# Expert-choice layers: small slot products dealt between the large ones, constant products during the choice

**Profile.** The page is one execution under the profiler, slowest core; times in us unless marked ns, Lnnn a source line. Parts: engine busy times, 40 slices in busy tenths (PEclk is TensorE's granted clock), DMA queues, the critical chain, the costliest instruction groups (busy, mean ns, idle before and its releaser), DMA issues. The chain is left out here.

```text
span 710.9 us, 10199 instructions; the slowest of 8 cores (701.8 to 710.9 us)
## 1 busy us (share of the span) xinstructions
PE 565.2 (79%) x3504; PEld 459.4 (65%) x3504; DVE 526.7 (74%) x1135; ACT 366.0 (51%) x558; POOL 202.4 (28%) x164
## 2 busy tenths in 40 slices
PE   2049977999950799298999987899996739899996
PEld 2039965777630699276777765788874626677774
DVE  3794867677637478669999967766748778999984
ACT  2335723666620465356666642566652325765663
POOL 3663634010011056322572205000004332233310
PEclk9998978999975689679999999999997958999999
DMA  5600000110000000252211000010100023112001
GB/s 168 157 22 2 2 0 16 30 30 21 13 0 0 1 1 2 59 128 61 61 31 31 0 1 12 22 29 23 24 2 0 1 59 90 30 31 59 1 1 30
DMA packets 29177, 22.26 MB, mean 31 GB/s; under 512 B 3807, under 2 KB 25331, under 8 KB 29126
## 3 DMA queue, kind: packets, MB, share of 16 engines
q1 hardware_dynamic: 29126, 21.61, 11.8%
HBM read 17.41 MB, written 0.52 MB: 25 GB/s over the span
## 5 line engine op out<-in xcount | busy, mean ns | idle before, releaser
L729 DVE CUSTOM_DVE_ANT_0 ec_sums<-ec_ps_s,k_within 128x256 f32<-128x256 f32 x128 | 48.2, 421 | 21.9 <-PE ec_ps_s L857 21.8
L600 DVE TENSOR_TENSOR fe_hl<-fe_h,fe_hh 128x1024 fp32r<-128x1024 f32 x36 | 55.7, 1589 | 7.7 <-ACT fe_hh L565 7.3
L600 DVE TENSOR_TENSOR de_hl<-de_h,de_hh 128x1024 fp32r<-128x1024 f32 x36 | 55.6, 1586 | 7.8 <-ACT de_hh L565 7.5
L723 DVE TENSOR_REDUCE b_mx<-b_ps_s 128x2 f32<-128x512 f32 x64 | 43.2, 688 | 20.4 <-PE b_ps_s L857 20.3
L565 ACT ACTIVATE fe_hh<-fe_h 128x1024 fp32r<-128x1024 f32 x36 | 37.2, 1057 | 36.6 <-DVE fe_h L595 22.8
L565 ACT ACTIVATE de_hh<-de_h 128x1024 fp32r<-128x1024 f32 x36 | 37.1, 1056 | 36.7 <-DVE de_h L595 19.7
L1018 ACT ACTIVATE ec_pT<-ec_ps_t 128x512 f32<-128x512 f32 x64 | 38.1, 598 | 29.2 <-PE ec_ps_t L879 28.0
L1018 ACT ACTIVATE b_pT<-b_ps_t 128x512 f32<-128x512 f32 x64 | 37.8, 596 | 21.6 <-PE b_ps_t L870 20.9
L595 DVE TENSOR_TENSOR fe_h<-fe_h,fe_ps_g 128x1024 f32<-128x1024 f32 x36 | 42.2, 1212 | 1.9 <-PE fe_ps_g L520 1.9
L595 DVE TENSOR_TENSOR de_h<-de_h,de_ps_g 128x1024 f32<-128x1024 f32 x36 | 42.2, 1212 | 1.9 <-PE de_ps_g L520 1.9
L870 PE MATMUL b_ps_t<-b_qm,b_kz 128*128 128x256 f32 x128 | 36.4, 320 | 3.3 <-DVE b_qm L737 2.0
(11 more groups left out here) (513 smaller groups left out, 1788.5 us busy)
## 6 DMA issues: line engine op xcount, KB each, us to landing
w_raw<-in_L_ffn_w SPq DMA_DIRECT2D x16, 256.0 KB, 3.5
d_raw<-in_L_ffn_routed_up SPq DMA_DIRECT2D x8, 256.0 KB, 3.0
d_raw<-in_L_ffn_routed_down SPq DMA_DIRECT2D x8, 256.0 KB, 3.9
f_raw<-in_L_ffn_routed_up SPq DMA_DIRECT2D x8, 256.0 KB, 2.8
f_raw<-in_L_ffn_routed_down SPq DMA_DIRECT2D x8, 256.0 KB, 3.4
b_kz<-b_ks SPq DMA_DIRECT2D x28, 64.0 KB, 2.0
ec_kz<-ec_ks SPq DMA_DIRECT2D x28, 64.0 KB, 2.1
k_va<-in_c_sel SPq DMA_DIRECT2D x2, 512.0 KB
```

What stands on the lines that cost most here:

```text
L600: dve.tensor_tensor(hl[m % 2][:, HALVES[half], :], h[m % 2][:, HALVES[half], :], hh[m % 2][:, HALVES[half], :].bitcast(F32), ALU.subtract) ...
L723: ins = dve.tensor_reduce(mx[:, u, :], ps_s[:, head % 2, :, :], AX.X, ALU.max)
L729: ins = dve.tensor_tensor_reduce(sums[:, head % 2, c, :], ps_s[:, head % 2, c, :], dist["within"][:, c, :], 1.0, LOWEST, ALU.add, ALU.max, ...
```

**Timings so far.**

| what | before |
| --- | --- |
| median of 3 runs | 712.2 us (711.08 to 713.27) |
| the profiled execution | 712.69 us |
| its span, slowest core | 710.9 us |
| spans of the 8 cores | 701.8 to 710.9 us |
| TensorE busy | 565.2 us (79%) |
| VectorE busy | 526.7 us (74%) |
| ScalarE busy | 366.0 us (51%) |
| GpSimd busy | 202.4 us (28%) |
| mean granted TensorE clock, all cores | 0.906 to 0.918 |

**Computes.**

```python
def _L0_ffn_ref(x, router_w, w1, b1, w2, b2):
    ...
    capacity = max(1, int(Sz * CAP_FACTOR / E) + 1)                  # 65 of 256 tokens, 8 experts
    scores = softmax(einsum('bsd,ed->bse', x, router_w), axis=-1)
    gate_vals, sel_idx = top_k(swapaxes(scores, 1, 2), capacity)
    tokens = x[b_idx, sel_idx]
    h = gelu(einsum('becd,edh->bech', tokens, w1) + b1, approximate=False)
    y = einsum('bech,ehd->becd', h, w2) + b2
    gated = y * gate_vals[..., None]
    return zeros_like(x).at[b_idx, sel_idx].add(gated)

x = x + 0.5 * _L0_ffn_ref(_layernorm(x), ...)        # layer "a"
x = x + _L0_attn_ref(_layernorm(x), W_qkv)           # layer "b"
x = x + 0.5 * _L0_ffn_ref(_layernorm(x), ...)        # layer "c"
x = x + 0.5 * _L1_ffn_ref(_layernorm(x), ...)        # layer "d", top-2 of 8 experts
x = x + _L1_attn_ref(_layernorm(x), ...)             # "ec", "em"
x = x + 0.5 * _L1_ffn_ref(_layernorm(x), ...)        # layer "f"
```

**Change tried.** The slot products are dealt out: three pairs of them behind each of the four parts of `up(0)` and `up(1)`, and behind the first three of `down(0)`. VectorE stores them in step 1, behind `store_y(0)`, and makes its first `spread` after `rest_of_h(1)`. In layer "c" alone (`warm_up=True`), TensorE gets products of 512 constant columns whose results nobody reads: 42 behind the transposes ahead of the choice, 10 behind those after it, and 4 at the head of the experts' block.

```diff
@@ -278,7 +278,7 @@
     chain(dve.tensor_tensor(gate, key[:, :, :], lg[:, :, :], ALU.mult))
 
 
-def gates_expert_choice(nc, tag, T, ahead):
+def gates_expert_choice(nc, tag, T, ahead, warm_up=False):
 
 
 
@@ -297,6 +297,7 @@
         cnt = n.sb("cnt", [ROWS, NG, 2])
         ps = n.ps("ps", [ROWS, NG, SEQ])
         ps_g, ps_c = (n.ps(k, [P, NG, CH, ROWS]) for k in ("ps_g", "ps_c"))
+        idle = n.ps("idle", [P, 512])
         s_c, s_in, s_out, s_p, s_tp = (n.sem(k) for k in ("chain", "shifted", "exp_done", "probs", "turned"))
         s_g, s_back = n.sem("gates_rows"), n.sem("turned_back")
         s_hi = n.sem("xn_hi")
@@ -331,12 +332,16 @@
                     ins = pe.transpose(ps[:, g, c * P:(c + 1) * P],
                                        by_chunk[:, c, g * GB:(g + 1) * GB, :].rearrange("p b e -> p (b e)"), ident[:, :])
             ins.then_inc(s_tp, 1)
+            if warm_up:
+                keep_warm(pe, T, idle[:, :], 42)
             pe.wait_ge(s_g, 1)
             for g in range(NG):
                 for c in range(CH):
                     pe.transpose(ps_g[:, g, c, :], wk[:, g, c * P:(c + 1) * P], ident[0:ROWS, 0:ROWS])
                     ins = pe.transpose(ps_c[:, g, c, :], cum[:, g, c * P:(c + 1) * P], ident[0:ROWS, 0:ROWS])
             ins.then_inc(s_back, 1)
+            if warm_up:
+                keep_warm(pe, T, idle[:, :], 10)
 
         @block.vector
         def _(dve):
@@ -1275,7 +1280,7 @@
                         second(u - 1)
 
 
-def chosen_ffn(nc, tag, T, W, split_here, pool_first=None):
+def chosen_ffn(nc, tag, T, W, split_here, pool_first=None, warm_up=False):
 
 
 
@@ -1370,13 +1375,15 @@
             store_chosen(dve, BATCH - 1, 1)
             dve.wait_ge(s_tg, 1)
             dve.tensor_tensor(tg[:, :, :, 2], gates[:, :, :], tg[:, :, :, 1].bitcast(F32), ALU.subtract).then_inc(s_tg, 1)
-            dve.wait_ge(s_slot, 1)
-            by_slot = ps_t[0:CAP, :, :].rearrange("p b d -> p (b d)")[:, 0:BATCH * E * 4].rearrange("p (k f) -> p k f", f=4)
-            dve.tensor_copy(tg_sum[:, 0, :], by_slot[:, :, 0]).then_inc(s_sum, 1)
-            dve.tensor_copy(tg_sum[:, 1, :], by_slot[:, :, 1]).then_inc(s_sum, 1)
-            dve.wait_ge(s_sum, 2)
-            dve.tensor_tensor(tg_sum[:, 1, :], by_slot[:, :, 2], tg_sum[:, 1, :], ALU.add).then_inc(s_sum, 1)
-            dve.wait_ge(s_sum, 3)
+
+            def store_slots():
+                dve.wait_ge(s_slot, 1)
+                by_slot = ps_t[0:CAP, :, :].rearrange("p b d -> p (b d)")[:, 0:BATCH * E * 4].rearrange("p (k f) -> p k f", f=4)
+                dve.tensor_copy(tg_sum[:, 0, :], by_slot[:, :, 0]).then_inc(s_sum, 1)
+                dve.tensor_copy(tg_sum[:, 1, :], by_slot[:, :, 1]).then_inc(s_sum, 1)
+                dve.wait_ge(s_sum, 2)
+                dve.tensor_tensor(tg_sum[:, 1, :], by_slot[:, :, 2], tg_sum[:, 1, :], ALU.add).then_inc(s_sum, 1)
+                dve.wait_ge(s_sum, 3)
 
             def store_y(e):
                 dve.wait_ge(s_y, e + 1)
@@ -1408,7 +1415,13 @@
                     rest_of_y(step - 3)
                 if 2 <= step <= E + 1:
                     gate(step - 2)
-                if 1 <= step <= E:
+                if step == 1:
+                    store_y(0)
+                    store_slots()
+                    rest_of_h(1)
+                    spread_tokens(dve, 0, range(BATCH // 2), s_spread[0])
+                    continue
+                if 2 <= step <= E:
                     spread_tokens(dve, step - 1, range(BATCH // 2), s_spread[0])
                     store_y(step - 1)
                 if step < E:
@@ -1421,6 +1434,8 @@
         @block.tensor
         def _(pe):
             by_slot = ps_t[0:CAP, :, :].rearrange("p b d -> p (b d)")[:, 0:BATCH * E * 4].rearrange("p (b e f) -> p b e f", e=E, f=4)
+            if warm_up:
+                keep_warm(pe, T, ps_h[:, 0, :], 4)
             for b in range(BATCH):
                 pe.wait_ge(s_at, b + 1)
                 if b >= 2:
@@ -1446,7 +1461,10 @@
                         pe.wait_ge(s_gelu[half], e)
                     for c in range(2 * half, 2 * half + 2):
                         ins = three(pe, ps_h[:, c, 0:NW], weights(e), (slice(None), 0, slice(c * P, (c + 1) * P)), tokens, True, True)
-                    ins.then_inc(s_up[half], 1)
+                        if c == 2 * half + 1:
+                            ins.then_inc(s_up[half], 1)
+                        if e < 2:
+                            turn_slots(3)
 
             def down(e):
                 pe.wait_ge(s_hh, e + 1)
@@ -1456,11 +1474,13 @@
                 for c in range(FC):
                     ins = three(pe, ps_y[:, 0:NW], weights(e), (slice(None), 1, slice(c * D, (c + 1) * D)),
                                 (hh[:, e % 2, c, :], hl[:, e % 2, c, :]), c == 0, c == FC - 1)
+                    if e == 0 and c < FC - 1:
+                        turn_slots(3)
                 ins.then_inc(s_y, 1)
 
             def turn(e):
                 pe.wait_ge(s_yT, e + 1)
-                pe.wait_ge(s_sum, 2 if not e else 3)
+                pe.wait_ge(s_sum, 3)
                 if e:
                     pe.wait_ge(s_gated, e)
                 for b in range(BATCH):
@@ -1480,19 +1500,23 @@
                                         start=first, stop=e == E - 1 and j == 1, skip_group_check=True)
                 ins.then_inc(s_scat, 1)
 
-            def turn_slots():
-                pe.wait_ge(s_tg, 2)
-                for b in range(BATCH):
-                    for e in range(E):
+            left = [(b, e) for b in range(BATCH) for e in range(E)]
+
+            def turn_slots(count):
+
+                if len(left) == BATCH * E:
+                    pe.wait_ge(s_tg, 2)
+                for _ in range(count):
+                    if left:
+                        b, e = left.pop(0)
                         for c in range(CH):
                             ins = pe.matmul(by_slot[:, b, e, :], at[:, b, c, e, :], tg[:, b * CH + c, e, :], start=c == 0, stop=c == CH - 1)
-                ins.then_inc(s_slot, 1)
+                        if not left:
+                            ins.then_inc(s_slot, 1)
 
             for step in range(E + 3):
                 if step < E:
                     up(step)
-                if step == 0:
-                    turn_slots()
                 if 2 <= step <= E + 1:
                     turn(step - 2)
                 if 1 <= step <= E:
@@ -1545,15 +1569,15 @@
                 act.activation(oT[:, k * 512:(k + 1) * 512], ps_o[:, k, :], ACT.Copy).then_inc(s_oT, 1)
 
 
-def expert_choice_ffn(nc, tag, T, W, ahead, pool_experts=None, loads=()):
+def expert_choice_ffn(nc, tag, T, W, ahead, pool_experts=None, loads=(), warm_up=False):
 
     with ExitStack() as ctx:
         n = Names(nc, ctx, tag)
         T = dict(T, logits=n.sb("logits", [P, TILES, E]), gates=n.sb("gates", [P, TILES, E]), slots=n.sb("slots", [P, TILES, E]),
                  xn=n.sb("xn", [P, TILES, D]), xn_hi=n.sb("xn_hi", [P, TILES, D], F32R), xn_lo=n.sb("xn_lo", [P, TILES, D], F32R))
         normalise_and_route(nc, tag + "r", T, W["router"], split_x=False, ahead=ahead, loads=loads)
-        gates_expert_choice(nc, tag + "g", T, ahead)
-        chosen_ffn(nc, tag + "e", T, W, ahead["gathering"], pool_experts)
+        gates_expert_choice(nc, tag + "g", T, ahead, warm_up)
+        chosen_ffn(nc, tag + "e", T, W, ahead["gathering"], pool_experts, warm_up=warm_up)
 
 
 def token_choice_ffn(nc, tag, T, router, weights, pool_after={}, loads=()):
@@ -1642,7 +1666,7 @@
                             for r, g, c in ((2, E - 2, E), (0, 0, 0)))
             expert_choice_ffn(nc, "a", T, W0, first, prepare_layer0, [(*pair, s_l0) for pair in layer0_loads])
             attention(nc, "b", T, attn0, None, T["x"], True)
-            expert_choice_ffn(nc, "c", T, W0, later)
+            expert_choice_ffn(nc, "c", T, W0, later, warm_up=True)
 
         mlp = {"o": n.sb("wo", [P, D]), "up": n.sb("w1", [P, F]), "down": n.sb("w2", [P, FC, D]), "b1": n.sb("bf1", [P, FC])}
         for k in ("bo", "g1", "be1", "b2", "g2", "be2", "bv"):
```

**After the run.** New time over old: 1.0087, so slower.

The changed kernel takes 719.62 us (median of 20 runs, 710.25 to 728.03), the kernel before 711.39 us (20 runs beside it). The ratio is 1.0087, with a 95% interval of 1.0067 to 1.0106: slower by 0.9%, some 6 us.

A forecast was written before the change was run, and what follows sets the result against it. TensorE, its rate set by the granted clock, was taken to bound the kernel where the change acts; 4.5 us from the experts in two layers plus 0.6 net from the constant products made 5.1, so 712.2 becomes 707.1 us, range 703.5 to 711.3.

The forecast's parts named there:

- that the dealt-out small products would leave the clock at full: Experts' block, both layers: large products beside the small ones run at 0.111 us each instead of about 0.190.
- The forecast gain of 4.5 us in the two layers: Experts' blocks: layer "c" saves 1.7 us plus about 0.3 behind, layer "a" 2.1 plus about 0.4, all on the path.
- Its strongest rival: Clock falls inside up(0), 36 products at half clock in both layers, about 715 us; slower by over 0.3% had chance 0.09.
- 2.0 to 2.5 us for each layer: Experts' block: 1.7 and about 0.3 us saved in layer "c", 2.1 and about 0.4 in layer "a".
- the wait of some tenths ahead of down(1): Experts' block: VectorE's later store of the slots costs a wait of some tenths of a us, at most.
- bring the gathering forward by 1.6 us: Layer "c": at full clock the gathering ends at 239.3 instead of 242.0, counted as 1.6 us earlier.
- give about 1 us back at the block's end: Layer "c", end of the choice: the 10 constant products outlast VectorE's last copies, costing about 1 us.
- 0.6 us net: Layer "c", constant products: 1.6 us gained at the gathering, about 1 us given back at the block's end.
- the ten at 2.2 us: Layer "c", behind the transposes back: 10 constant products run about 2.2 us, VectorE's last copies only about 1.
- the half-clock case of the ten: Part of the strongest rival: the 10 constant products, too, delay the block's end at half clock.

**Why the prediction was wrong.**

Forecast were 707.1 us, 5.1 us less; measured was a kernel slower by 0.87%, with a median of 719.62 us against 711.39.

**The main cause.** With the small products dealt between the large ones, the clock falls on some cores soon after the first of them, and where it falls it stays at half until only large products are left. In the profiled execution of the changed kernel five of 16 stages (two layers on eight cores) had 13.7 us at half clock in a row, against 3.4 or 6.8 us behind the single block of small products before. Such a stage takes 62.6 to 63.0 us in the first layer, where it took 56.2 to 58.2 before. The other eleven had no such stretch, but the slowest of eight cores makes the time. With the dealing alone the kernel was slower by 0.40%: the median core took 707.2 us (707.0 before) and the slowest 713.7 (710.2 before), and in its profiled run the two slowest cores were the two with such a stretch. With two large products added to each group, or with half of the small ones left out, none of 16 stages had it, nor had any of the 48 stages in three profiled kernels with the small products in one block.

**The step that failed first: that the dealt-out small products would leave the clock at full.** The forecast gain of 4.5 us in the two layers hung on it, and the prediction took it as the likeliest case without a row that showed such a mixture. Its strongest rival, that the clock falls inside up(0) (the first large products of the experts) and stays at half through all 36 large ones of up(0), up(1) and down(0), named what happened, and priced it at about 715 us. But it took the fall for something that happens in both layers alike, and gave no price to the case that some cores fall and others do not. The fall came in five, two and three of 16 stages in the three profiled kernels with all the small products dealt out and nothing added; one run of the changed kernel has its eight cores within 2.1 us and takes 710.25 us, the median run takes 719.62. Nor did the prediction reckon that small products slow down too: a group of three large and six small ones took 0.77 us at full clock and 1.41 at half. The page "TensorE: Matmul & The Clock Gate" of the Trainium skill says, in its section on the clock gate, that full rate is released by activity and that the point of the transition varies from run to run of one kernel. The traces show such a difference between the cores of one run: they run one and the same list, and five stages of 16 have the long stretch and eleven do not. The profile's busy time does not show which: TensorE is busy 5.00 of 5.00 us at half clock.

**The gain without a fall was mis-sized, too.** Stages that kept the full clock took 56.7 to 57.0 us in the first layer, no less than the 56.2 to 56.5 us of the five best cores before. The forecast had read 2.0 to 2.5 us for each layer from a core with 6.8 us at half clock; only five of the 16 stages before had that, the other eleven had 3.4. Against such a core's 58.1 to 58.2 us the full clock does save 1.1 to 1.6. On core 1, which had 3.4 us at half clock in the kernel before and none with the dealing alone, the time from the first product of up(0) to the store of the first y shrank from 9.96 to 9.19 us, by 0.77 us. The shorter block has its price: 64 small products in one run took 3.8 us, dealt out they take some 0.068 us each, 4.4 us. Then the gain was given back, and more. VectorE used to store the slots and make the first `spread` while TensorE was at up(1), with idle time ahead of them and behind; now both stand behind the store of y. With the dealing alone VectorE and TensorE on core 1 show this, the rest of h (L1411) behind the slots' stores, and down(1) behind it:

```profile
63.03 0.49 DVE L1392 TENSOR_SCALAR ae_yT<-ae_ps_yt,w_b 128x260 f32<-128x260 f32 x1 [2.98 <-PE ae_ps_yt L437]
63.44 0.18 DVE L1382 COPY ae_tg_sum<-ae_ps_yt 65x32 f32<-65x32 f32 x1
...
63.97 1.31 DVE L1411 TENSOR_TENSOR ae_hl<-ae_h,ae_hh 128x1040 fp32r<-128x1040 f32 x1
```

```profile
64.27 0.60 PE L1487 MATMUL ae_ps_yt<-k_ident,ae_yT 128*65 128x128 f32 x4
65.38 0.36 PE L435 MATMUL ae_ps_yt<-ae_hh,w_wh 128*128 128x260 f32 x1 [0.51 <-issue]
```

The rounded h had been ready since 61.85 us, but VectorE came to it only at 63.97, so TensorE stood for 0.51 us. Counted from the first product, VectorE's gate of expert 0 (its product with `y`) came after 11.83 us before and after 12.30 with the dealing, and the first copy of the output after 42.29 and 42.91. So the wait of some tenths ahead of down(1), which the prediction had allowed for, was right, but the stage as a whole lost more than it had gained. On core 2 of the changed kernel VectorE is busy 4.93 of 5.00 us from 65 to 70 us and TensorE 4.49: behind the dealt stage VectorE sets the pace.

**The constant products cost more than they bring.** In the third layer 42 of them, ahead of the end of the choice, and ten behind its last transposes were to bring the gathering forward by 1.6 us and give about 1 us back at the block's end, 0.6 us net, with the ten at 2.2 us. The ten took 2.56 to 2.61 us at full clock, and 3.9 to 4.6 us on nine of 16 cores in the two profiled kernels that have them: TensorE is idle again for 1.1 to 2.6 us before the choice is through, and on those nine the clock falls about then. The block's end waits for them: the choice took 21.2 to 23.5 us instead of 19.5, so 1.8 to 4.1 us were given back instead of about 1. The experts of that layer, with the gathering at their head, got at most 1.7 us shorter (49.4 against a usual 51.1). With nothing dealt out, the constant products made the kernel slower by 0.33%; without the ten, the other 46 gave a ratio of 0.9999 (0.9979 to 1.0019). The prediction had the half-clock case of the ten only in its rival.

What stays open is why the clock falls on one core and not on the next. The traces narrow it down: all ten long stretches in the three kernels begin 1.8 to 2.3 us after the first small product, and in the other 38 stages the clock holds although the mixture goes on for 8.2 us, so it is not that a longer mixture gives the clock more chances to fall. That points to the moment at which a core enters the stage, but no run varied it. Nor does a total show what taking the ten out of the whole change brings (717.85 against 719.62 us, with overlapping intervals).

**What to carry to other kernels.**

A block of small products costs the clock once, for a short time; the same products spread between large ones can hold it down for the whole spread. It needs to happen on one core only, as the slowest one decides. So look at every core's clock in the stage, not at the mean or at one core. Work put in only to hold the clock must end well ahead of the next point where engines meet, and must reach up to the work that is to profit.

**What the runs showed of the hardware.**

- In the 128 stages of eight profiled kernels, half clock behind or among the small products lasted 3.4, 6.8 or 13.7 us and no other length; 13.7 us came in ten stages, all of them with the 64 small products dealt out and nothing added beside them.
- The ten falls began 1.8 to 2.3 us after the first small product, and the clock came back 2.2 to 3.1 us after the end of the last one. In between it stayed at half although TensorE was busy all the time (13.50 of 13.50 us on core 3 of the changed kernel in layer "a").
- A small product (65 stationary columns, 4 moving) takes some 0.06 us in one run of 64 (3.80 us on core 1 before), and dealt out 0.068 us at full clock and 0.13 us at half clock (the group's 0.77 and 1.41 us less three large ones of 0.12 and 0.215, over six).
- On core 3 of the changed kernel TensorE was idle from 233.0 us; the clock was still 1.0 until 235.1 us and fell 0.2 us before work came back.
